# Moving the row variance of x1 from VectorE's statistics to ScalarE's squares

## The diff under test

VectorE's residual sum also accumulates each row's sum. One small operation turns the four sums into negated means, in place of four row statistics and four aggregations. ScalarE squares the rows with that as its bias, its accumulator gives the sum of squares, and the square root is taken of that sum. The normalization adds the negated mean. The squares are written into `xf`, which the normalization then overwrites.

```diff
+        xsum = sb("xsum", [P, T], F32)
+        xvar = sb("xvar", [P, T], F32)
...
+            def x1_spread(b):
+                a.wait_ge(x1_mean, b + 1)
+                a.wait_ge(xf_low_ready, b)
+                settle(a)
+                for t in range(T):
+                    a.activation(xf[:, t, :], x_tile(b, t), ACT.Square, bias=c3[:, t:t + 1], accum_out=xvar[:, t:t + 1]).then_inc(x1_stats_t, 1)
+                a.wait_ge(x1_stats_t, T * (b + 1))
+                a.activation(sd[:, 2, :], xvar[:, :], ACT.Sqrt, bias=eps[:, 0:1], scale=1.0 / D / SX / SX).then_inc(x1_dev, 1)
+
...
                 if leaving is not None:
-                    spread(2, x1_dev, (x1_mean, T * (leaving + 1)), 0, 1.0 / SX / SX)
+                    x1_spread(leaving)
...
-                spread(2, x1_dev, (x1_mean, T * b), 0, 1.0 / SX / SX)
+                x1_spread(b - 1)
...
-            spread(2, x1_dev, (x1_mean, T * B), 0, 1.0 / SX / SX)
+            x1_spread(B - 1)
...
-                    v.scalar_tensor_tensor(x, Z_PS[:, t, :], cf[:, 1, t:t + 1], x, ALU.mult, ALU.add).then_inc(x1_ready, 1)
+                    v.scalar_tensor_tensor(x, Z_PS[:, t, :], cf[:, 1, t:t + 1], x, ALU.mult, ALU.add, accum_out=xsum[:, t:t + 1]).then_inc(x1_ready, 1)
...
             def x1_stats(b):
-                stats(2, b, lambda t: x_tile(b, t), lambda t: [(x1_ready, T * b + t + 1)], x1_stats_t, x1_mean)
+                v.wait_ge(x1_ready, T * (b + 1))
+                v.wait_ge(xf_ready, T * b)
+                v.tensor_scalar(c3[:, :], xsum[:, :], -1.0 / D, None, ALU.mult).then_inc(x1_mean, 1)
...
-                    v.tensor_scalar(xf[:, t, :], x_tile(b, t), mv[:, 2, t, 0:1], cf[:, 2, t:t + 1], ALU.subtract, ALU.mult).then_inc(xf_ready, 1)
+                    v.tensor_scalar(xf[:, t, :], x_tile(b, t), c3[:, t:t + 1], cf[:, 2, t:t + 1], ALU.add, ALU.mult).then_inc(xf_ready, 1)
```

## What the kernel has to compute

```python
def _layernorm(x, axis=-1, eps=1e-05):
    m = jnp.mean(x, axis=axis, keepdims=True)
    v = jnp.var(x, axis=axis, keepdims=True)
    return (x - m) / jnp.sqrt(v + eps)
...
    x = L0_attn_x
    x = x + _layernorm(_L0_attn_ref(_layernorm(x, axis=-1), ...), axis=-1)      # x is now x1
    x = x + _layernorm(_L0_ffn_ref(_layernorm(x, axis=-1), ...), axis=-1)
    return x
```

## The kernel as it stood

| | |
|---|---|
| median of 3 runs | 737.92 us |
| profiled execution | 737.12 us, span 735.4 us |
| PE (TensorE) busy | 605.6 us, 82% of the span |
| DVE (VectorE) busy | 444.4 us, 60% |
| ACT (ScalarE) busy | 442.8 us, 60% |
| POOL (GpSimd) busy | 325.1 us, 44% |
| residual sums of x1 (L1645) | 32, the first at 53.6 us, the last at 231.7 us |

### One profiled run, no edit

The page is one execution under the profiler, slowest core; times in us unless marked ns, Lnnn a source line. Parts: engine busy times, 40 slices in busy tenths (PEclk is TensorE's granted clock), DMA queues, the critical chain, the costliest instruction groups (busy, mean ns, idle before and its releaser), DMA issues. The chain is left out here.

```text
span 735.4 us, 17008 instructions
## 1 busy us (share of the span) xinstructions
PE 605.6 (82%) x5031; PEld 517.4 (70%) x5031; DVE 444.4 (60%) x1224; ACT 442.8 (60%) x875; POOL 325.1 (44%) x437
## 2 busy tenths in 40 slices
PE   4778888788868898977879999999999999998200
PEld 3657677677746787856659777889998998887100
DVE  4479899999876635422447433344444446677862
ACT  2657767766655765633536757666765665776553
POOL 4000435654557242644643323333443556753584
PEclk9989999999978999988989999999999999999755
DMA  7563655452452421112103202122211159651468
GB/s 257 176 218 122 203 176 154 134 173 82 151 196 93 131 78 33 54 35 60 38 30 95 82 30 73 46 66 81 83 44 51 59 109 205 121 87 45 105 130 152
DMA packets 45273, 78.26 MB, mean 106 GB/s; under 512 B 16962, under 2 KB 30596, under 8 KB 44804
## 3 DMA queue, kind: packets, MB, share of 16 engines
q1 hardware_dynamic: 33204, 47.14, 19.6%
q0 software_dynamic: 11984, 30.03, 17.3%
HBM read 48.17 MB, written 28.98 MB: 105 GB/s over the span
## 5 line engine op out<-in xcount | busy, mean ns | idle before, releaser
L1481 ACT ACTIVATE X<-banks,b1T,tab 128x256 f32<-128x256 f32 (+1 forms) x320 | 153.0, 533 | 149.6 <-PE banks L525 109.1
L523 PE MATMUL banks<-X,W 128*128 128x256 f16 (+1 forms) x640 | 168.2, 266 | 9.8 <-DVE X L1956 7.0
L1949 DVE SCALAR_TENSOR_TENSOR stage<-X,tab,stage 128x512 f16<-128x512 f32 (+1 forms) x160 | 108.1, 696 | 109.7 <-ACT stage L1487 84.3
L806 POOL DMA_INDIRECT y_rows<-X,tb x72 | 80.9, 1124 | 210.8 <-DVE X L1973 196.6
L525 PE MATMUL banks<-X,W 128*128 128x256 f16 (+1 forms) x640 | 168.1, 266 | 1.0 <-issue 0.9
L523 PE MATMUL banks<-W,stage 128*128 x576 | 159.8, 277 | 10.5 <-issue 7.3
L524 PE MATMUL banks<-X,W 128*128 128x256 f16 (+1 forms) x640 | 167.4, 265 | 0.4 <-issue 0.4
L525 PE MATMUL banks<-W,stage 128*128 x576 | 159.8, 277 | 6.6 <-issue 6.6
L524 PE MATMUL banks<-W,stage 128*128 x576 | 159.8, 277 | 3.8 <-issue 3.5
L1487 ACT ACTIVATE stage<-X,tab 128x512 f16<-128x512 f32 (+1 forms) x160 | 106.9, 677 | 10.4 <-ACT X L1481 6.4
L781 POOL DMA_INDIRECT table<-pay,slot_i x64 | 75.8, 1184 | 55.2 <-PE banks L1010 34.3
(11 more groups left out here) (294 smaller groups left out, 1015.4 us busy)
## 6 DMA issues: line engine op xcount, KB each, us to landing
stage<-in_L_ffn_W SPq DMA_DIRECT2D x10, 1024.0 KB
W<-in_L_ffn_W SPq DMA_DIRECT2D x6, 1024.0 KB, 8.9
X<-in_L_attn_x SPq DMA_DIRECT2D x8, 512.0 KB
out<-X SPq DMA_DIRECT2D x8, 512.0 KB, 3.8
xf_rows<-zone SPq DMA_DIRECT2D x8, 512.0 KB
u_rows<-b2b SPq DMA_DIRECT2D x8, 512.0 KB
X<-y_rows POOLq DMA_DIRECT2D x8, 512.0 KB
away<-W SPq DMA_DIRECT2D x1, 2048.0 KB, 7.5
```

The lines of the kernel that those rows point to most:

```text
L523: pe.matmul(o, lh, rh, start=first, stop=False)
L806: g.indirect_dma_start(out=y_rows, out_offset=bass.IndirectOffsetOnAxis(ap=tb[:, j % ROWS, h, 1:2], axis=0), in_=y32[:, j % 2 * HALVES + h ...
L1481: a.activation(h32[:, m % 2, r * BT:(r + 1) * BT][:, span(j, p)], PS[m][:, r * BT:(r + 1) * BT][:, span(j, p)], ACT.Gelu, bias=b1T[:, bass ...
L1949: v.scalar_tensor_tensor(o[1], src, tab[:, 1, bass.ds(e, 1)], o[0], ALU.mult, ALU.subtract).then_inc(h_low, 1)
```

## Expected

The prediction took attention as a chain of steps, with expert blocks keeping TensorE nearly full, so a step's loss reaches the end. 7.8 us for six loop steps plus 1.3 gave 9.1 us: 747 us, range 743 to 751.

## On the chip

The edit cost 1.8% of the run time.

With the change the kernel takes 752.98 us (median of 10 runs, 749.03 to 756.73), and the kernel before, timed beside it, 739.0 us (10 runs, 735.85 to 743.28). The ratio is 1.0184, with a 95% interval of 1.0154 to 1.0215: slower by 13.6 us by the ratio, or 14.0 us by the two medians. Ratios compare fast runs alone and medians take all runs, so the two can differ.

The account below looks back on a forecast made before the run.

Parts of the forecast that it names:

- VectorE's saved statistics are worth nothing, since it waits for the totals anyway: VectorE after the residual sum: 1.67 us of statistics and aggregations go, but an earlier end only lengthens its wait for ScalarE's totals.
- The squares lie on the path, and the step is longer by what the normalization is late: ScalarE behind the totals: four squares, 1.5 to 1.84 us, precede the 0.30 us root; normalization and step end 1.3 us later.
- 1.3 us a loop step, 7.8 us for six: Six loop steps: each normalization starts some 1.3 us late and each step ends 1.3 us later, 7.8 us together.
- 1.3 us for the last two images: Behind the loop: last step's spread has less ahead, last image's runs beside the first expert block; 1.3 us for both.
- The strongest way to the other side, VectorE binding over the whole step: Wait before VectorE's bounds closes up; 1.3 us a step come off for seven steps, about 729 us; chance of faster 0.06.

## Looking back

### Why the prediction was right about the way, and too low

The prediction was 747 us, with a range of 743 to 751, and slower as by far the likeliest case. The measured 752.98 us (ratio 1.0184, 13.6 us) lies beyond the range.

The main cause is the one that was named. ScalarE's root of the x1 variance stands right behind the copy of an expert's totals, and VectorE's normalization needs the root. The change put four squares with accumulator reads ahead of it at that place. With the change less its squares, everything on VectorE's side left in, the kernel took 733.89 us beside 735.51 for the kernel before, ratio 0.9996; with the squares of the six loop images alone it took 744.43 us beside 734.39, 10.0 us more, with a ratio of 1.0198 (14.5 us). With the squares added to the kernel before, VectorE's statistics left in, it took 747.02 us beside 735.51, ratio 1.0114 (8.4 us). Four squares of the same size in each loop step, but at a place where ScalarE idles, cost about 2.5 us, where their added time is 11.8 us; the interval of those 2.5 us reaches down to none.

Point by point:

- *VectorE's saved statistics are worth nothing, since it waits for the totals anyway.* Right in effect, but the wait that grew is not the one that was named. The wait for the totals stayed at 0.56 us; the time went into the wait ahead of it, for the norms that ScalarE also gives out behind its square of the weights: 1.87 us after the change, 0.39 us before. With that relief alone the time did not move.
- *The squares lie on the path, and the step is longer by what the normalization is late.* Right in the mechanism. VectorE waits 1.56 us for the root, a wait that was not there.
- *1.3 us a loop step, 7.8 us for six.* This is the step that failed, a term that was mis-sized: the six steps grew by 12.05 us in the trace, 2.0 us each. A square was priced by a 128x256 copy out of PSUM with an immediate scale, 0.38 us, or 0.46 us with its accumulator read. The square reads SBUF and takes its bias from memory: it takes 0.49 to 0.51 us, and with the accumulator read between them the squares start as far apart. The root starts 0.22 us behind the start of the last accumulator read. From the first square's start to the root's end that is 2.41 us, where 1.8 to 2.1 had been reckoned, and the normalization starts 1.63 us late. The forecast's own prices do not give its 1.3 us either: from the root's old start at 134.09 us, four squares and the root would end at 135.9 to 136.2, where 136.2 to 136.4 was put down, and that is 0.85 to 1.2 us past the normalization's old start at 135.04. That the slip went towards the measured value was luck. Up to 0.4 us more came behind it in the same step: the four operations of the normalization took 1.63 us instead of 1.38 in one step (1.38 again in the next), and VectorE waited about half a microsecond for TensorE's transposes.
- *1.3 us for the last two images.* The second mis-sized term: the last step grew by 7.5 us in the profiled execution. The root of image 6 came 2.25 us later behind its residual sum (6.60 instead of 4.35); the product that ends the attention took 4.78 us instead of 3.77; and two copies waited 4.0 us longer. Of the first, about 0.8 us is the change's mechanism again, less than the squares take because ScalarE had idled 1.20 us ahead of the root; the rest is a wait of 1.27 us earlier in ScalarE's order that no run ties to image 6's squares. The second goes with the clock, see below. In the third the copies wait for TensorE's products, and why these ended late no run explains. With the squares of these two images alone the time was 1.0056 of before, 4.1 us (2.6 by the medians), and their root 0.79 us late.
- *The strongest way to the other side, VectorE binding over the whole step.* It did not come about; between the residual sum and the normalization VectorE idles in each of the six loop steps, 0.2 to 1.0 us before the change and 3.2 to 4.0 us after it.

That the loss grows with the squares in proportion is not what was found: with two squares of four the normalization was 0.5 us late and the kernel only 2.6 us longer. In the two traces compared, a wait of VectorE for TensorE's transposes, which stood there without squares, took up the difference; that this is so in general is not shown.

### What to carry to other kernels

An operation that is moved to a less busy engine is paid for at its new place in that engine's order, not by busy shares: find the first result behind it that another engine waits for, and price everything that now stands in front of it. Take the price from a row with the same operands (SBUF or PSUM, bias from memory or immediate, accumulator or none), and add the accumulator's read and the wait for it to land. Time that is taken away is worth something only as far as the next wait: if the engine already waits behind the operation that goes, shortening it lengthens the wait.

### What the runs showed of the hardware

With the change, a square of 128x256 with a bias from memory and an accumulator takes 0.49 to 0.51 us, its accumulator read 0.18 to 0.19 us, and the next square starts 0.09 us behind the start of that read. The Trainium skill, "ScalarE: Activation LUTs", section "What ACT_TABLE_LOAD costs", gives an ACTIVATE whose bias is a 128x1 operand about 280 ns plus 0.833 ns for each column, by which 0.49 us is the estimate for 256 columns; the trace agrees, with 0.49 to 0.51. By the overlap of 93 ns that the same section states for neighbours, the estimate of the spacing would be 0.40 us, and 0.40 to 0.42 us is where the trace has the accumulator read start, with the next square another 0.09 us on.

On VectorE an accumulator was nearly free: the residual sum of 128x256 took 0.48 us with and without, and its four pieces started 0.40 to 0.41 us apart, 1.62 us for all instead of 1.57 until the next operation could start.

The granted clock of TensorE was lower in places where it had not been before. In the last step it falls in both kernels, to 0.50 from 211.9 to 222.1 us before the change and from 223.7 to 237.2 us after it. After the change, the two windows around the attention's last product read so (length, busy time and count of TensorE, its weight loads, VectorE, ScalarE and GpSimd, then granted clock, DMA share and GB/s):

```profile
228.00:234.00 6.00, 3.06 (x15) 2.18 (x14) 3.46 (x11) 3.19 (x4) 4.70 (x14) 0.50 0.74 301
234.00:240.00 6.00, 6.00 (x31) 5.14 (x30) 3.36 (x4) 3.07 (x3) 5.01 (x5) 0.73 0.17 27
```

TensorE was busy for half of the first window, at the clock's lower level of 1.2 GHz, and the product that fills the second began at that level: it took 4.78 us, and 3.77 us before, where the clock was back at 2.4 GHz when it had just begun. In the six loop steps the clock stood at its full level throughout before the change (granted clock 1.00 from 53.6 to 207.7 us); after it, two of the six steps have a stretch at the lower one (0.50), behind TensorE's transposes of the normalized rows. TensorE had idled 1.71 and 1.73 us ahead of these transposes; in the other four steps it idled 1.64 to 2.12 us there and kept the full clock, so that idle time alone does not decide it. One of the two steps took 28.14 us, where the three behind it, without such a stretch, took 27.4. Whether the clock makes that difference is not shown: with the squares added to the kernel before, five of the six steps have a shorter stretch of that kind, and three of these steps took 27.25 to 27.39 us. The loss in the loop does not come from it, since the three steps of 27.4 us at the full clock are already 1.9 us longer than those of 25.5 before. One step of the change without its squares has such a stretch too, so it is not the squares' alone.
